# A down product in seven-product form over two thirds of its rows, in an attention and feed-forward layer

## What was changed

The 24 row blocks of the down product are split: blocks 16 to 23 stay plain, blocks 0 to 15 go through a seven-product scheme. It takes the chunks in pairs (j and j + 4), the row blocks in two halves and the 1024 outputs in two halves; each of the seven products has 8 matmuls, and the plain part has 32 matmuls for a pair of chunks. Sums of `h` (three before the products, one more before the last) are made by VectorE for each pair; sums of the weights are made once, in the first pass, and one of them is kept in HBM and read again in each pass. The first product is copied out by ScalarE into the result buffer of chunk j before its bank takes the next product on top; VectorE then adds the products in halves of 512 outputs. The stage list has four D items of a pair each.

```diff
-STAGE = (("D", 0), ("O", 0), ("O", 1), ("D", 1), ("O", 2), ("D", 2), ("O", 3), ("D", 3),
-         ("O", 4), ("D", 4), ("O", 5), ("T", 0), ("D", 5), ("O", 6), ("T", 1), ("O", 7),
-         ("D", 6), ("T", 2), ("T", 3), ("D", 7))
+STAGE = (("D", 0), ("O", 0), ("O", 1), ("D", 1), ("O", 2), ("O", 3), ("D", 2), ("O", 4),
+         ("O", 5), ("T", 0), ("O", 6), ("T", 1), ("O", 7), ("D", 3))
+NG = 4
+NB = 2 * NG
...
+    t4_hbm = nc.dram_tensor("t4s", [128, NB * 512], BF16)
...
+            t4w = A("t4w", [128, NB, 512], BF16)
...
+        t2w = E(nc.sbuf_tensor("t2w", [128, NB, 512], BF16))
...
+            s12 = A("s12", [128, 2, NB, 128], BF16)
+        with overlay() as A:
+            s4 = A("s4", [128, NB, 128], BF16)
...
+            t1w = A("t1w", [128, NB, 512], BF16)
...
+        bank_d = (bank_a[0], bank_a[1], bank_e[0], bank_e[1])
...
+        def res_of(k):
+            return dres[:, 1 if k < 4 else 0, :]
...
-            def down(P, k):
-                bank = d_bank(k)
-                if k == 0:
+            def down_product(bank, lhs, rhs, first, last):
+                for i in range(NB):
+                    mm = t.matmul(bank, lhs(i), rhs(i), start=(first and i == 0),
+                                  stop=(last and i == NB - 1), skip_group_check=True)
+                return mm
+
+            def down_plain(bank, k, hl, first):
+                for m in range(4 * NG, NM):
+                    mm = t.matmul(bank, h[:, m, k * 128:(k + 1) * 128],
+                                  wd[:, m, hl * 512:(hl + 1) * 512],
+                                  start=(first and m == 4 * NG), stop=(m == NM - 1),
+                                  skip_group_check=True)
+                return mm
+
+            def down(P, j):
+                lo, hi = j, j + 4
+                a, b, c, e = bank_d
+
+                def h_of(chunk, half):
+                    return lambda i: h[:, 4 * (i // 2) + 2 * half + i % 2,
+                                       chunk * 128:(chunk + 1) * 128]
+
+                def w_of(half, hl):
+                    return lambda i: wd[:, 4 * (i // 2) + 2 * half + i % 2,
+                                        hl * 512:(hl + 1) * 512]
+
+                if j == 0:
                     S.wait_ge(t, "silu11", (P, NPAIR - 1))
                     S.wait_ge(t, "h11", (P, NPAIR - 1))
-                elif k == 1:
+                    S.wait_ge(t, "h12", (P, NPAIR - 2))
+                else:
+                    S.wait_ge(t, "down_part", (P, j - 1, "c11"))
+                if P == 0 and j == 0:
+                    for g in range(NG):
+                        S.wait_ge(t, f"wd_ld{g}", 0)
+                mm = down_product(a, h_of(lo, 0), w_of(0, 0), True, True)
+                S.then_inc(mm, "down_prod", (P, j, "p1"))
+                S.wait_ge(t, "h_sums", (P, j, "h_sums"))
+                if P == 0 and j == 0:
+                    S.wait_ge(t, "w_sums", (NG - 1, 4))
+                if j > 0:
+                    S.wait_ge(t, "down_part", (P, j - 1, "c21"))
+                mm = down_product(b, lambda i: s12[:, 1, i, :], lambda i: t2w[:, i, :],
+                                  True, True)
+                S.then_inc(mm, "down_prod", (P, j, "p6"))
+                if j > 0:
+                    S.wait_ge(t, "down_part", (P, j - 1, "c12"))
+                else:
                     S.wait_ge(t, "u3", (P, NPAIR - 1, 1))
-                else:
-                    S.wait_ge(t, "d_sum", (P, k - 2))
-                for m in range(NM):
-                    if k == 0 and m == 0:
-                        S.wait_ge(t, "h12", (P, NPAIR - 2))
-                    if k == 0 and m == NM - 2:
-                        S.wait_ge(t, "h12", (P, NPAIR - 1))
-                    if P == 0 and k == 0 and m % 4 == 0:
-                        S.wait_ge(t, f"wd_ld{m // 4}", 0)
-                    for hl in range(2):
-                        mm = t.matmul(bank[:, hl * 512:(hl + 1) * 512],
-                                      h[:, m, k * 128:(k + 1) * 128],
-                                      wd[:, m, hl * 512:(hl + 1) * 512],
-                                      start=(m == 0), stop=(m == NM - 1))
-                S.then_inc(mm, "d_proj", (P, k))
+                mm = down_product(c, lambda i: s12[:, 0, i, :], lambda i: t1w[:, i, :],
+                                  True, True)
+                S.then_inc(mm, "down_prod", (P, j, "p5"))
+                if j > 0:
+                    S.wait_ge(t, "down_part", (P, j - 1, "c22"))
+                mm = down_product(e, h_of(hi, 0), w_of(0, 1), True, True)
+                S.then_inc(mm, "down_prod", (P, j, "p7"))
+                S.wait_ge(t, "dp1_copy", (P, j))
+                down_product(a, h_of(lo, 1), w_of(1, 0), False, False)
+                if j == 0:
+                    S.wait_ge(t, "h12", (P, NPAIR - 1))
+                    if P == 0:
+                        S.wait_ge(t, f"wd_ld{NG}", 0)
+                        S.wait_ge(t, f"wd_ld{NG + 1}", 0)
+                S.then_inc(down_plain(a, lo, 0, False), "down_prod", (P, j, "p2"))
+                S.wait_ge(t, "t4_ld", P)
+                S.wait_ge(t, "down_part", (P, j, "u2"))
+                down_product(b, h_of(hi, 1), lambda i: t4w[:, i, :], True, False)
+                S.then_inc(down_plain(b, hi, 0, False), "down_prod", (P, j, "p4"))
+                S.wait_ge(t, "down_part", (P, j, "u3"))
+                S.then_inc(down_plain(e, hi, 1, True), "down_prod", (P, j, "p22"))
+                S.wait_ge(t, "h_sums", (P, j, "h_sum4"))
+                S.wait_ge(t, "down_part", (P, j, "w22"))
+                down_product(c, lambda i: s4[:, i, :], w_of(1, 1), False, False)
+                S.then_inc(down_plain(c, lo, 1, False), "down_prod", (P, j, "p3"))
...
-            def d_residual(P, k):
-                S.wait_ge(v, "d_proj", (P, k))
-                if k >= 2:
-                    S.wait_ge(v, f"out{k % 2}", (P, k - 2))
+            def down_first(P, j):
+                lo, hi = res_of(j), res_of(j + 4)
+                a, b, c, e = bank_d
+                S.wait_ge(v, "dp1_copy", (P, j))
+                S.wait_ge(v, "down_prod", (P, j, "p6"))
+                S.then_inc(v.tensor_tensor(lo[:, 512:1024], b, lo[:, 0:512], ALU.add),
+                           "down_part", (P, j, "u2"))
+                S.wait_ge(v, "down_prod", (P, j, "p7"))
+                S.wait_ge(v, "down_part", (P, j, "u2"))
+                if j > 0:
+                    S.wait_ge(v, "out_hi", (P, j + 3))
+                S.then_inc(v.tensor_tensor(hi[:, 0:512], e, lo[:, 512:1024], ALU.add),
+                           "down_part", (P, j, "u3"))
+                S.wait_ge(v, "down_part", (P, j, "u3"))
+                S.then_inc(v.tensor_tensor(hi[:, 512:1024], c, hi[:, 0:512], ALU.add),
+                           "down_part", (P, j, "w22"))
+                S.wait_ge(v, "down_part", (P, j, "w22"))
+                for res, k, cols in ((lo, j, slice(512, 1024)), (hi, j + 4, slice(0, 512)),
+                                     (hi, j + 4, slice(512, 1024))):
+                    inst = v.scalar_tensor_tensor(res[:, cols], res[:, cols],
+                                                  INV127 * INV127, ln1_of(P, k)[:, cols],
+                                                  ALU.mult, ALU.add)
+                S.then_inc(inst, "down_part", (P, j, "res"))
+            def down_half(P, j, k, bank, cols, what):
+                res, acc = res_of(k), 0 if cols.start == 0 else 7
+                st = stats[:, d_slot(k), :]
+                own = ln1_of(P, k)[:, cols] if what == "c11" else res[:, cols]
+                S.then_inc(v.scalar_tensor_tensor(res[:, cols], bank, INV127 * INV127, own,
+                                                  ALU.mult, ALU.add,
+                                                  accum_out=st[:, acc:acc + 1]),
+                           "down_part", (P, j, what))
...
+            def down_last(P, j):
+                a, b, c, e = bank_d
+                left, right = slice(0, 512), slice(512, 1024)
+                S.wait_ge(v, "down_part", (P, j, "res"))
+                S.wait_ge(v, "down_prod", (P, j, "p2"))
+                down_half(P, j, j, a, left, "c11")
+                S.wait_ge(v, "down_prod", (P, j, "p4"))
+                down_half(P, j, j + 4, b, left, "c21")
+                S.wait_ge(v, "down_prod", (P, j, "p22"))
+                down_half(P, j, j + 4, e, right, "c22")
+                down_moments(P, j, j + 4, "c22")
+                S.wait_ge(v, "down_prod", (P, j, "p3"))
+                down_half(P, j, j, c, right, "c12")
+                down_moments(P, j, j, "c12")
+
+            def hidden_sums(P, j):
+                lo, hi = j, j + 4
+                if j > 0:
+                    S.wait_ge(v, "down_prod", (P, j - 1, "p5"))
+                    S.wait_ge(v, "down_prod", (P, j - 1, "p6"))
+                else:
+                    S.wait_ge(v, "h11", (P, 2 * NG - 1))
```

(204 more changed lines are left out.)

6 lines of the change are left out of this document (3 added, 3 removed).

## The program it belongs to

```python
# x: [16, 2048, 1024] f32; 16 heads of 64; HIDDEN 3072; integer weights times 1/127
q = elu(x @ Wq.T) + 1;  k = elu(x @ Wk.T) + 1;  v = x @ Wv.T        # per head
KV = einsum('bshd,bshe->bhde', k, v)
out = einsum('bshd,bhde->bshe', q, KV) / (q . k.sum(tokens) + 1e-6)
x = layernorm(x + out @ Wo.T)
h = silu(x @ wg.T) * (x @ wu.T)          # wg, wu: [3072, 1024]
x = layernorm(x + h @ wd.T)              # wd: [1024, 3072], the down product
```

## Where the time went without the edit

| what | value |
|---|---|
| time, median of 3 runs | 1457.75 us (1456.59 to 1581.93) |
| the profiled execution | 1453.77 us, span 1452.2 us on its slowest core |
| spans of the 8 cores | 1438.6 to 1452.2 us |
| granted TensorE clock | 0.989 to 0.993 of full |
| TensorE busy | 1385.6 us, 95% of the span |
| VectorE, ScalarE, GpSimd busy | 716.8, 572.5, 384.8 us |
| chain that ended last | TensorE 83%, of which down matmuls (L448) 23% |
| idle time of TensorE before down matmuls | 1.6 us in all |

### Its profile

One profiled execution on the slowest core, in us unless ns is written; L12 is line 12 of the kernel. 1 busy time (PEld: TensorE's weight loads), 2 busy tenths in 40 slices (PEclk: granted clock), 3 DMA queues, 4 the chain that ended last, 5 costly groups with the idle time before them and its releaser, 6 DMA issues.

```text
span 1452.2 us, 20855 instructions; the slowest of 8 cores (1438.6 to 1452.2 us)
## 1 busy us (share of the span) xinstructions
PE 1385.6 (95%) x6439; PEld 633.4 (44%) x6568; DVE 716.8 (49%) x1162; ACT 572.5 (39%) x860; POOL 384.8 (26%) x324
## 2 busy tenths in 40 slices
PE   5899889999788999999999999999999999999997
PEld 2444434444333444444444444444444444444443
DVE  0215557778586666323466642346664234666411
ACT  2434435555563333345433334533333454333223
POOL 3524434433765333100022210002221000222100
PEclk9999999999999999999999999999999999999999
DMA  8949998966954667654344456444445534444011
GB/s 104 160 70 188 216 203 221 219 165 168 152 137 138 206 186 209 176 137 109 138 153 153 153 174 138 103 144 153 153 152 175 138 102 142 153 152 155 10 49 58
DMA packets 121100, 214.75 MB, mean 148 GB/s; under 512 B 72864, under 2 KB 75936, under 8 KB 119456
## 3 DMA queue, kind: packets, MB, share of 16 engines
q1 hardware_dynamic: 95520, 146.30, 32.5%
q0 software_dynamic: 17408, 37.75, 17.6%
q10 hardware_dynamic: 8064, 29.36, 6.1%
HBM read 182.98 MB, written 51.38 MB: 161 GB/s over the span
## 4 chain that ended last, share of the span: by engine, by line
PE 83%; DMA 7%; issue 4%; DVE 3%; POOL 1%; ACT 1%; SPq 0%; DVEq 0%; ACTq 0%; POOLq 0%
PE ps L423 40%; PE ps L448 23%; PE ps L307 13%; PE ps L368 7%; DMA gu_ring<-gu 3%; DMA gus<-gu_ring 2%; DMA wv<-wv_t 1%; DMA q_in<-qs 1%; PE ps L321 1%; DVE q_tm L511 1%; DVE zr L520 1%; DMA ln1T<-ln_bf 0%; DVE tsum L604 0%; DVE gu_ring L542 0%; POOL xT L1007 0%
## 5 line engine op out<-in xcount | busy, mean ns | idle before, releaser
L423 PE MATMUL ps<-ln1T,gu_ring 128*128 128x512 bf16 x1506 | 346.2, 379 | 5.4 <-DVE q_tm L511 3.9
L448 PE MATMUL ps<-wd,h 128*128 128x512 bf16 x1506 | 333.4, 379 | 1.6
L423 PE MATMUL ps<-tsum,gu_ring 128*128 128x512 bf16 x1128 | 263.7, 380 | 1.3
L991 POOL TENSOR_TENSOR h<-tmp_u,silu 128x512 bf16<-128x512 f32 x48 | 55.6, 1157 | 681.0 <-DVE h L667 365.4
L423 PEld LDWEIGHTS ps<-ln1T,gu_ring 128*128 128x128 bf16 x1536 | 150.1, 98 | 185.5 <-issue 5.4
L448 PEld LDWEIGHTS ps<-wd,h 128*128 128x128 bf16 x1536 | 150.3, 98 | 181.2
L423 PEld LDWEIGHTS ps<-tsum,gu_ring 128*128 128x128 bf16 x1152 | 113.1, 98 | 137.2 <-issue 2.2
L580 DVE SCALAR_TENSOR_TENSOR dres<-ps,ln_bf 128x1024 f32<-128x1024 f32 x32 | 39.2, 1225 | 210.7 <-PE ps L448 210.7
L307 PE MATMUL ps<-wq,xT 128*128 128x512 bf16 x505 | 116.7, 383 | 8.1 <-DVE q_tm L511 5.0
L856 ACT ACTIVATE silu<-ps 128x512 bf16<-128x512 f32 x48 | 28.7, 597 | 238.7 <-PE ps L423 238.6
L307 PE MATMUL ps<-wv,xT 128*128 128x512 bf16 x504 | 115.6, 379 | 3.8 <-DMA wv<-wv_t 3.4
(11 more groups left out here) (108 smaller groups left out, 1547.7 us busy)
## 6 DMA issues: line engine op xcount, KB each, us to landing
gu_ring<-gus SPq DMA_DIRECT2D x92, 896.0 KB, 6.5
gus<-gu_ring SPq DMA_DIRECT2D x24, 896.0 KB, 9.4
out<-dres ACTq DMA_DIRECT2D x32, 512.0 KB, 2.7
gu_ring<-gu POOLq DMA_DIRECT2D x48, 256.0 KB, 8.8
x_f<-x ACTq DMA_DIRECT2D x24, 512.0 KB, 4.3
xT<-xt POOLq DMA_DIRECT2D x6, 1024.0 KB, 19.1
wd<-wdi POOLq DMA_DIRECT2D x6, 1024.0 KB, 12.1
kvwo_r<-kvwo SPq DMA_DIRECT2D x3, 1792.0 KB, 9.0
```

Of the source, the lines that this page charges most:

```text
L423: mm = t.matmul(gu_banks[b][mat], gu_ring[:, slot, block * 512 + j * 128: block * 512 + (j + 1) * 128], t_of[operand][:, j, :], start=(fir ...
L448: mm = t.matmul(bank[:, hl * 512:(hl + 1) * 512], h[:, m, k * 128:(k + 1) * 128], wd[:, m, hl * 512:(hl + 1) * 512], start=(m == 0), stop= ...
L991: S.then_inc(p.tensor_tensor(h[:, 2 * pair + 1, 512:1024], tmp_u[:, C22, :], silu[:, 1, :], ALU.mult), "h22", (P, pair))
```

## Measured

The kernel now needs 4.0% more time.

The kernel became slower: 1515.27 us (median of 4 runs, 1509.10 to 1521.12) against 1457.75 us, the time that the forecast starts from, a ratio of 1.040, 95% interval 1.032 to 1.047. The profiled execution took 1521.12 us, its slowest core 1519.6 us.

A forecast was written before the change was run, and what follows sets the result against it. TensorE alone was taken to set the pace in the changed stage. Saved matmuls, last-pass waits, waits of the other three passes and first-pass VectorE work gave 1457.8 - 27.6 + 11.1 + 39 + 2 = 1482.3 us, range 1463 to 1495.

The forecast's parts named there:

- The saving: Down stages, TensorE: a pair of chunks goes from 96 matmuls to 88, 128 fewer in all, removing 27.6 us.
- The copy: Second product on bank a waits for ScalarE's copy: about 2.3 us twice per earlier pass, 9.6 us in the last.
- The four O in a row: Ahead of the last D item: 20.7 us of TensorE work against ScalarE's 24.3, VectorE held by token sums; 8 us estimated.
- what a wait costs: Down stages: TensorE's waits enter the sum as 39 us and 11.1 us, with no term for the clock.
- the 2 us for the first pass: First pass: the added VectorE work was put at 2 us.
- 39 + 11.1: Waits in the down stages: 13 us in each of three passes, 39 us; last pass 9.6 us and 1.5 us more.

## Looking back

### Why the prediction was wrong in size, and right in direction

The forecast was 1482 us, 24.5 us over the 1457.75 us before; measured was 1515.27 us, 57.5 us over it and outside the range of 1463 to 1495. The main cause of the outcome is that the new form puts waits on TensorE, where there were next to none: 46 to 51 us in the down stages and 8 to 18 us in the first pass by core, and half a clock behind them. They outweigh the 27.6 us that 128 fewer matmuls save. Below, D is a down product of a pair of chunks, O an output projection of one chunk, and a stage the list of both behind a pass.

- **The saving, right.** Said: 32 matmuls fewer in a pass, 6.9 us at 0.216 us each, 27.6 us in all. With the waits nearly gone (the stores of the weight sums moved behind the loads, the copy in a buffer of its own and earlier, one O moved), a stage of the first three passes took 105.0 to 105.5 us on one core against 110.5 before, with the clock at 1.00 and 476 of 480 matmuls at 0.216 us.
- **The copy, right in mechanism and near in size.** Said: the second product waits for ScalarE's copy, which waits for a store and stands behind the norms; 2.3 us twice in each of three stages and 3.2 us three times in the last. (Its own terms give 15.7 less 13.8, or 1.9 us, and not 2.3, and 3.0 us, and not 3.2.) Measured: 5.8 to 6.3 us in each of the three stages, where 4.6 was forecast, and 8.9 to 9.1 us in the last, where 9.6 were forecast: 3.8 us once, with a table load of ScalarE in it, and 2.6 us twice. With the stores moved and the copy freed as well, the ratio fell from 1.028 to 1.003.
- **The four O in a row, right in size, partly wrong in place.** Said: 8 us a stage, through VectorE's token sums and the copy ahead of the last D. Measured: 5.5 to 9.6 us, but TensorE stood ahead of the last two O, mostly for the query load. SyncE issues that load of the last O behind a transpose that waits for the norm of three chunks before. Ahead of the last D there was no wait. With one O moved away, besides the two changes above, a stage had at most 1.5 us of waiting in it on every core.
- **Failed: what a wait costs.** The sum counted a wait as its idle time, and so put the clock behind it at nothing. On core 3 a stage would then take 110.5 - 6.9 + 12.3 = 115.9 us, the last one 83.0 - 6.9 + 8.9 = 85.0. They took 119.9 to 120.9 and 89.7 on the same core: 4 to 5 us more each, 18 us in all. With the waits filled with useless matmuls the last stage took 85.6 us, so it is the clock. In the last stage of the slowest core it is granted at 0.50 (1.2 GHz) for about 5 us after TensorE has stood for 3.9 us, and at 1.00 (2.4 GHz) again then. The Trainium skill, page "TensorE: Matmul & The Clock Gate", section "What's actually happening", says that the clock is throttled by default and that activity releases it; the trace agrees, with 0.50 behind the stand and 1.00 after some work.
- **Failed: the 2 us for the first pass.** The sum priced the added work of VectorE, and did not look at who waits for it. SyncE's store of a weight sum stood ahead of the weight loads in its list and waited for VectorE's sum of a later moment, 90.3 us in all on the slowest core. Loads came late, and the gate and up products of the first pass took 156 to 177 us by core, not 146.7. With the stores two pairs later and nothing else changed they took 146.6 to 150.3 us, and the ratio was 1.028 and not 1.040. The core that lost most there, 30 us, is the slowest of the profile.

On core 3, the terms add up to what was measured there: 45.9 us of waiting in the stages, where 50 (39 + 11.1) was forecast, 18.4 us of clock, 12.2 us of first pass and 1.5 us of later gate and up products, less 27.6, make 50.4 us. So the idle time of the stages was about right, and the two missing terms are 18 us of clock and 10 us of first pass, up to 28 us on the slowest core.

### What to carry to other kernels

When a change cuts work on an engine that never waited, count the dependencies it adds, for each how long that engine can bridge, and what stands ahead of the releasing instruction in its own engine's list; a store that waits for a sum blocks the loads behind it as well. Price a wait of TensorE at more than its idle time: on core 3, twelve waits of 2.4 to 6.0 us cost 18 us beyond it. And where the releasing side is the tight one, give its small hand-over (a copy of 0.6 us) a buffer of its own and a place ahead of the long work: the two together were worth 2.5% here.

### What the runs showed of the hardware that was not expected

- Useless matmuls can make a kernel faster. 50 of them in the waits of a stage shortened it from 120.9 to 117.6 us.
- The clock after a wait depends on more than its length. In the kernel after, from the first pass on and over all cores, all 24 waits of over 4.5 us and 29 of 32 between 3.4 and 4.5 us were followed by matmuls at half clock, but only 23 of 44 between 2.3 and 2.8 us. Of two waits of 2.37 and 2.35 us on core 0, the first was followed by slow matmuls (2.44 us for eight, then 3.07) and the second by none (1.89). Even 3 of the 20 waits of 1.0 to 1.4 us had half clock behind them, all three in the first pass, where several waits follow one another.
- All 8 cores ran dense matmuls at the full clock: 1.00 on every core in the gate and up products between 740 and 850 us, 0.216 us for each matmul of 512 columns. The Trainium skill, page "TensorE: Matmul & The Clock Gate", section "Seeing it yourself", states a limit of 13/16 of the clock once three cores of a die run dense matmuls. No such level appears in this stretch; the measurement decides here.
